# A pre-layernorm block on eight cores: layernorm through bf16 copies, and two weight loads per group moved from the up-projection's block into the down-projection's

## The diff under test

The cast chunks go straight into the layernorm's output tile in place of the two-chunk buffer `xbf`. In the second layernorm VectorE makes the casts, inside the attention's output loop, and ScalarE makes only the squares. The four broadcast banks are copied from PSUM to bf16 tiles in SBUF, and the subtraction and the multiplication take whole chunks of 1024 in place of halves; in the second layernorm the subtraction reads the bf16 chunk. In each group the resets and loads of the last two weight pairs move from the first block to the second, where the resets follow the evictions of output chunks 1 and 3.

```diff
+    bMb = sbA("bMb", [128, 1024], BF16)
+    bRb = sbA("bRb", [128, 1024], BF16)
...
         if with_bc:
             bcM0, bcM1, bcR0, bcR1 = PG0, PG1, PU0, PU1
+            sx0, sx1, sq0, sq1 = PM0, PM1, PD0, PD1
         else:
             bcM0, bcM1, bcR0, bcR1 = PM0, PM1, PD0, PD1
+            sx0, sx1, sq0, sq1 = PG0, PG1, PM0, PM1
...
                 for k in range(KC):
-                    if not xbf_on_s:
+                    if xbf_ready is not None:
+                        wt(t, "sV", xbf_ready(k))
+                    elif not xbf_on_s:
                         wt(t, "sV", tV0 + dt_bc + k + 1)
                     wt(t, "sS", tS0 + spc * (k + 1))
...
-                    t.matmul(PM0[0:1, :], ones128[:, :], xbf[:, par * T:par * T + 512],
+                    xb = out_tile[:, k * T:(k + 1) * T]
+                    t.matmul(sx0[0:1, :], ones128[:, :], xb[:, 0:512],
                              start=st, stop=sp)
...
-                if not xbf_on_s:
+                if not xbf_on_s and xbf_ready is None:
                     for k in range(KC):
                         for nm, vv in cast_wait(k):
                             wt(v, nm, vv)
-                        if k >= 2:
-                            wt(v, "sT", tT0 + dt_bc + k - 1)
-                        inc(v.tensor_copy(xbf[:, (k % 2) * T:(k % 2 + 1) * T],
+                        inc(v.tensor_copy(out_tile[:, k * T:(k + 1) * T],
                                           x_sb[:, k * T:(k + 1) * T]), "sV")
...
                 wt(v, "sT", tT0 + dt_bc + KC + 1)
+                v.tensor_copy(bMb[:, 0:512], bcM0[:, :])
+                v.tensor_copy(bMb[:, 512:1024], bcM1[:, :])
+                v.tensor_copy(bRb[:, 0:512], bcR0[:, :])
+                v.tensor_copy(bRb[:, 512:1024], bcR1[:, :])
+                v.drain()
                 for k in range(KC):
-                    for hh in range(2):
-                        xs = x_sb[:, k * T + hh * 512:k * T + (hh + 1) * 512]
-                        v.tensor_sub(tmpn[:, hh * 512:(hh + 1) * 512], xs,
-                                     (bcM0 if hh == 0 else bcM1)[:, :])
+                    xin_k = (out_tile[:, k * T:(k + 1) * T] if xbf_ready is not None
+                             else x_sb[:, k * T:(k + 1) * T])
+                    v.tensor_sub(tmpn[:, :], xin_k, bMb[:, :])
                     v.drain()
-                    for hh in range(2):
-                        os = out_tile[:, k * T + hh * 512:k * T + (hh + 1) * 512]
-                        v.tensor_mul(os, tmpn[:, hh * 512:(hh + 1) * 512],
-                                     (bcR0 if hh == 0 else bcR1)[:, :])
+                    v.tensor_mul(out_tile[:, k * T:(k + 1) * T], tmpn[:, :], bRb[:, :])
                     inc(v.drain(), "sV")
...
                     inc(v.scalar_tensor_tensor(xs, us, dv_sb[:, c:c + 1], xs,
                                                ALU.mult, ALU.add), "sV")
+                v.drain()
+                inc(v.tensor_copy(xln2[:, c * T:(c + 1) * T],
+                                  x_sb[:, c * T:(c + 1) * T]), "sV")
...
     ln2_nrm = emit_ln(xln2, with_bc=False,
-                      cast_wait=lambda k, b=p2v - 32: [("sV", b + 2 * k + 2)],
-                      xbf_on_s=True, t_pre_wait=("sV", p2v))
+                      cast_wait=lambda k: [("sV", p2b + 3 * k + 2)],
+                      xbf_ready=lambda k: p2b + 3 * k + 3)
...
-                for mp in range(8 * g + 4, min(8 * g + 12, MC)):
+                for mp in range(8 * g + 4, min(8 * g + 10, MC)):
                     wt(gp, "sPw", mp - 3)
...
-                        if hh == 1:
+                        if hh == 1 and ml < 6:
                             mp = m + 4
...
+            @blk.gpsimd
+            def _(gp):
+                for mp in range(8 * g + 10, min(8 * g + 12, MC)):
+                    wt(gp, "sPw", mp - 3)
+                    inc(gp.dma_start(wgbuf[:, (mp % 4) * D:(mp % 4 + 1) * D],
+                                     wg_d[mp, :, :], accum_op=ALU.add),
+                        f"sdG{mp % 4}", 16)
+                    inc(gp.dma_start(wubuf[:, (mp % 4) * D:(mp % 4 + 1) * D],
+                                     wu_d[mp, :, :], accum_op=ALU.add),
+                        f"sdW{mp % 4}", 16)
...
                         inc(v.scalar_tensor_tensor(xs, PD[sl % 2][:, :],
                                                    ds_sb[:, c:c + 1], xs,
                                                    ALU.mult, ALU.add), "sVd")
+                    if c in (1, 3):
+                        mp = 8 * g + 10 + (c - 1) // 2
+                        if mp < MC:
+                            for bb in (wgbuf, wubuf):
+                                for q2 in range(2):
+                                    v.tensor_max(
+                                        bb[:, (mp % 4) * D + q2 * (D // 2):
+                                           (mp % 4) * D + (q2 + 1) * (D // 2)],
+                                        negc[:, :], negc[:, :])
+                            inc(v.drain(), "sPw")
```

More of the change, by code:

```diff
@@ L153, in build_nc @@
     uln = sbA("uln", [128, KC * T], BF16)
-    xbf = sbA("xbf", [128, 2 * T], BF16)
     xsq = sbA("xsq", [128, 2 * T], BF16)
@@ L164, in build_nc, with emit_ln @@
         k5sd = sbA("k5sd", [32, 32], F32)
+    bMb = sbA("bMb", [128, 1024], BF16)
+    bRb = sbA("bRb", [128, 1024], BF16)
     mbf0 = sbA("mbf0", [128, 256], BF16)
     mbf1 = sbA("mbf1", [128, 256], BF16)
-    def emit_ln(out_tile, with_bc, cast_wait, xbf_on_s=False, t_pre_wait=None):
+    def emit_ln(out_tile, with_bc, cast_wait, xbf_on_s=False, t_pre_wait=None,
+                xbf_ready=None):
         tT0, tS0, tV0 = cnt["sT"], cnt["sS"], cnt["sV"]
         dt_bc = 1 if with_bc else 0
-        vc = 0 if xbf_on_s else KC
+        vc = 0 if (xbf_on_s or xbf_ready is not None) else KC
         spc = 2 if xbf_on_s else 1
@@ L200, in _ @@
                     st, sp = (k == 0), (k == KC - 1)
-                    t.matmul(PM0[0:1, :], ones128[:, :], xbf[:, par * T:par * T + 512],
+                    xb = out_tile[:, k * T:(k + 1) * T]
+                    t.matmul(sx0[0:1, :], ones128[:, :], xb[:, 0:512],
                              start=st, stop=sp)
-                    t.matmul(PM1[0:1, :], ones128[:, :], xbf[:, par * T + 512:par * T + 1024],
+                    t.matmul(sx1[0:1, :], ones128[:, :], xb[:, 512:1024],
                              start=st, stop=sp)
-                    t.matmul(PD0[0:1, :], ones128[:, :], xsq[:, par * T:par * T + 512],
+                    t.matmul(sq0[0:1, :], ones128[:, :], xsq[:, par * T:par * T + 512],
                              start=st, stop=sp)
-                    inc(t.matmul(PD1[0:1, :], ones128[:, :],
+                    inc(t.matmul(sq1[0:1, :], ones128[:, :],
                                  xsq[:, par * T + 512:par * T + 1024],
@@ L286, in _ @@
                             wt(v, nm, vv)
-                        if k >= 2:
-                            wt(v, "sT", tT0 + dt_bc + k - 1)
-                        inc(v.tensor_copy(xbf[:, (k % 2) * T:(k % 2 + 1) * T],
+                        inc(v.tensor_copy(out_tile[:, k * T:(k + 1) * T],
                                           x_sb[:, k * T:(k + 1) * T]), "sV")
                 wt(v, "sT", tT0 + dt_bc + KC)
[L292 to L295, removed]
+                v.tensor_scalar_mul(mean_sb[0:1, 0:512], sx0[0:1, :], INV_D)
+                v.tensor_scalar_mul(mean_sb[0:1, 512:1024], sx1[0:1, :], INV_D)
+                v.tensor_scalar_mul(var_sb[0:1, 0:512], sq0[0:1, :], INV_D)
+                v.tensor_scalar_mul(var_sb[0:1, 512:1024], sq1[0:1, :], INV_D)
                 v.drain()
@@ L375, in _ @@
                     if s_ >= 4:
-                        wt(t, "sV", tV0 + s_ - 3)
+                        cp, hp = (s_ - 4) // 2, (s_ - 4) % 2
+                        wt(t, "sV", tV0 + 3 * cp + hp + 1)
                     inc(t.matmul(ybanks[s_ % 4][:, :],
@@ L411, in _ @@
             wt(v, "sdA", 144)
+            tT0_ln2 = cnt["sT"]
             ybanks = (PU0, PU1, PD0, PD1)
@@ L430, in build_nc @@
     p2v = cnt["sV"]
+    p2b = p2v - 48
     ln2_nrm = emit_ln(xln2, with_bc=False,
-                      cast_wait=lambda k, b=p2v - 32: [("sV", b + 2 * k + 2)],
-                      xbf_on_s=True, t_pre_wait=("sV", p2v))
+                      cast_wait=lambda k: [("sV", p2b + 3 * k + 2)],
+                      xbf_ready=lambda k: p2b + 3 * k + 3)
     dump("xln2", xln2[:, :], [128, KC * T], BF16)
```

## The program it belongs to

```python
# D = 2048, state 256, rank 64, FFN width 8192, x: [1, 8192, 2048] fp32
x = x + attn(layernorm(x))
x = x + ffn(layernorm(x))

def attn(u):
    state = u @ W_b_rank @ W_b_state
    state = butterfly(state, A_factors)          # 8 levels, as one 256x256 matrix here
    return state @ W_c_rank @ W_c_model + D_vec * u

def ffn(h):                                      # 8-bit weights, zero point 128
    Wg, Wu, Wd = ((w - 128.0) * scale[:, None] for each weight)
    return (silu(h @ Wg.T) * (h @ Wu.T)) @ Wd.T
```

## The kernel as it stood

| | before |
|---|---|
| time, median of 3 runs (lowest to highest) | 1784.03 us (1782.26 to 1784.72) |
| profiled execution, its time and span | 1784.73 us, 1783.1 us |
| PE busy | 1432.1 us (80%) |
| VectorE (DVE) busy | 663.6 us (37%) |
| ScalarE (ACT) busy | 160.3 us (9%) |
| PE idle before L550, waiting for the block end at L444, 8 times | 90.7 us |
| PE idle at L480, waiting for the block end at L178, once | 45.0 us |
| ScalarE casts at L228, 16 | 16.4 us |
| loads of `wubuf`, 512 KB: from issue to landing, median | 7.0 us |
| period of an L563 eviction, two PSUM banks in turn | 1.73 us |

### Profiler output for the unedited kernel

The page is one execution under the profiler, slowest core; times in us unless marked ns, Lnnn a source line. Parts: engine busy times, 40 slices in busy tenths (PEclk is TensorE's granted clock), DMA queues, the critical chain, the costliest instruction groups (busy, mean ns, idle before and its releaser), DMA issues. The chain is left out here.

```text
span 1783.1 us, 16196 instructions; the slowest of 8 cores (1777.9 to 1783.1 us)
## 1 busy us (share of the span) xinstructions
PE 1432.1 (80%) x6370; PEld 629.1 (35%) x6370; DVE 663.6 (37%) x1007; ACT 160.3 (9%) x203; POOL 151.2 (8%) x166
## 2 busy tenths in 40 slices
PE   0414341997999799979997999899997999799993
PEld 0101010443444344434443444334443444344441
DVE  0474729322443244224422452235233522352131
ACT  0301250100010001100100001000000001001000
POOL 5000000110011101110111001100110011001000
PEclk9955585998999899989998999989998999899997
DMA  9100000743073306430553045403631273117105
GB/s 260 37 0 1 0 0 0 144 85 56 1 142 72 71 0 126 88 71 1 103 103 78 1 86 104 85 10 63 127 71 24 44 145 73 24 21 145 24 0 188
DMA packets 31816, 119.14 MB, mean 67 GB/s; under 512 B 2752, under 2 KB 2848, under 8 KB 31744
## 3 DMA queue, kind: packets, MB, share of 16 engines
q0 software_dynamic: 27520, 101.35, 28.9%
q1 hardware_dynamic: 4224, 16.78, 2.8%
HBM read 59.98 MB, written 8.39 MB: 38 GB/s over the span
## 5 line engine op out<-in xcount | busy, mean ns | idle before, releaser
L550 PE MATMUL PD<-h_sb,wd_grp 128*128 128x512 bf16 x2048 | 459.2, 388 | 90.7 <-PEq L444 90.7
L480 PE MATMUL PG<-xln,wgbuf 128*128 128x512 bf16 x2048 | 465.7, 381 | 56.8 <-PEq L178 45.0
L486 PE MATMUL PU<-xln,wubuf 128*128 128x512 bf16 x2048 | 462.9, 379 | 0.0
L550 PEld LDWEIGHTS PD<-h_sb,wd_grp 128*128 128x128 bf16 x2048 | 203.7, 100 | 346.3 <-issue 115.6
L563 DVE SCALAR_TENSOR_TENSOR x_sb<-PD,ds_sb,x_sb 128x512 f32<-128x512 f32 x256 | 192.2, 751 | 340.0 <-PE PD L550 340.0
L521 DVE SCALAR_TENSOR_TENSOR h_sb<-PU,us_sb,sg_sb 128x512 bf16<-128x512 f32 x128 | 96.1, 750 | 598.2 <-PE PU L486 596.1
L480 PEld LDWEIGHTS PG<-xln,wgbuf 128*128 128x128 bf16 x2048 | 200.6, 98 | 303.5 <-issue 65.3
L486 PEld LDWEIGHTS PU<-xln,wubuf 128*128 128x128 bf16 x2048 | 200.4, 98 | 241.6
L502 ACT ACTIVATE sg_sb<-PG,gs_sb 128x512 f32<-128x512 f32 x128 | 88.1, 689 | 736.0 <-PE PG L480 735.9
L456 POOL DMA_DIRECT2D wgbuf<-wg_d x60 | 51.3, 855 | 674.8 <-DVEq L535 674.8
L511 DVE TENSOR_TENSOR wd_grp<-negc 128x1024 bf16<-128x1024 bf16 x128 | 77.8, 683 | 3.1 <-PEq L537 2.7
(11 more groups left out here) (93 smaller groups left out, 298.0 us busy)
## 6 DMA issues: line engine op xcount, KB each, us to landing
wgbuf<-wg_d POOLq DMA_DIRECT2D x64, 512.0 KB, 5.0
wubuf<-wu_d POOLq DMA_DIRECT2D x64, 512.0 KB, 7.0
wd_grp<-wd_d POOLq DMA_DIRECT2D x16, 2048.0 KB, 17.9
x_sb<-u_in SPq DMA_DIRECT2D x4, 2048.0 KB, 26.3
out_d<-x_sb SPq DMA_DIRECT2D x4, 2048.0 KB, 16.6
wbr_sb<-wbr_d POOLq DMA_DIRECT2D x1, 256.0 KB, 9.6
wcm_sb<-wcm_d POOLq DMA_DIRECT2D x1, 256.0 KB, 13.5
wbs_sb<-wbs_d POOLq DMA_DIRECT2D x1, 32.0 KB, 10.6
```

The source lines that it names most:

```text
L480: mm = t.matmul(PG[par][:, :], wgbuf[:, (m % 4) * D + k * 128:(m % 4) * D + (k + 1) * 128], xln2[:, k * T + hh * 512:k * T + (hh + 1) * 51 ...
L486: mm = t.matmul(PU[par][:, :], wubuf[:, (m % 4) * D + k * 128:(m % 4) * D + (k + 1) * 128], xln2[:, k * T + hh * 512:k * T + (hh + 1) * 51 ...
L550: mm = t.matmul(PD[sl % 2][:, :], wd_grp[:, ml * D + c * 128:ml * D + (c + 1) * 128], h_sb[:, ml * T + hh * 512:ml * T + (hh + 1) * 512], ...
```

## On the chip

Faster: a run takes 5.8% less time than it did.

The kernel after takes 1681.98 us against 1784.99 us before (medians of ten executions each), a ratio of 0.9423 with a 95% interval of 0.9413 to 0.9433. That is 103 us less, where 104 us had been forecast.

What follows compares the result with a forecast made beforehand. PE was taken to set the feed-forward time except at block ends, which wait for the last weight loads to land. Idle -79, clock -13, stalls +14, layernorms -26 sum to -104 us: 1680 us, range 1664 to 1700.

Steps and rivals of the forecast that it cites:

- The idle at the block end: Feed-forward, before each down block: PE's eight idles, 90.7 us in all, each become 1.50 us, -78.7 us.
- PE's clock: Start of the down blocks: no half clock after the long idle, about 1.8 us in each of seven groups, -13 us.
- The resets between evictions: Down blocks: four resets hold DVE 2.5 us against two PE banks of 1.73 us; 1.0 us stall fourteen times, +14 us.
- The layernorms: Both serial layernorms, with the casts moved into the attention's output loop: together -26 us.
- The first normalization's idle: First layernorm: whole-chunk passes, the subtraction reading fp32 at about 1.21 us; -9 us.
- the second's part: Second normalization: from 2.76 to 1.55 us per chunk with whole bf16 chunks, -19 us, less 2.5 for copies.
- the second statistics: Second layernorm's statistics: ScalarE's sixteen casts leave, -12 us.
- the attention's output loop: Attention's output loop: DVE's new casts of 693 ns lengthen it by 12 us.
- The strongest way to the other side: Block end held by something other than the transfers and bf16 whole-chunk passes at 1.21 us: only stalls left, 1798 us.

## Looking back

### Why the prediction was right

The forecast was 1680 us and the kernel took 1681.98. The main cause of the gain is that the up-projection's block no longer ends with a wait for weight loads to land. Moving the two loads per group alone, with both layernorms as before, took the kernel from 1783.62 to 1704.31 us, -79.3 us; changing the layernorms alone took it to 1760.07 us, -23.6 us. Together that is the 103 us measured. Each mechanism of the forecast was borne out; that the sum came within 2 us is partly luck, since the clock gave about 3 us more than forecast and the layernorms 2 to 4 us less.

- **The idle at the block end, forecast -79 us: right.** The forecast read it from two groups of the kernel before: PE stood idle 13.20 us where a pair of loads had just been issued, and 1.50 us in the last group, which has none. After the change all eight idles come to 12.0 us, against 90.7: -78.7 us. That the landing was the holder was then shown: with the last pair of loads halved at the same place, the last load landed 2.56 us earlier on average over seven groups and PE's idle shrank by 2.57 us; with the loads moved but the resets left in the block, the idle was 4.0 us.
- **PE's clock, forecast -13 us: the cause right, the size low.** Behind the long idle PE's granted clock was 0.50, the lower of its two levels, 1.2 GHz, and the first eviction came 3.68 us after the first matmul; after 1.5 us of idle the clock stayed at 1.00 and it came after 2.00 us. The forecast put that at about 1.8 us in each of seven groups; its own two numbers give 1.68, or 11.8 us. The loss measured over the seven groups was 15.8 us, because in four of them the second eviction was late too, by 0.9 to 1.2 us. With -78.7 for the idle and +14.7 for the stalls this makes -79.8 us, against the 80.3 us by which the feed-forward part got shorter. The Trainium skill, page "TensorE: Matmul & The Clock Gate", section "What's actually happening", gives a half-rate clock to an array that has been idle; the traces agree with the level, 0.50 behind idles of 12.5 and 13.2 us.
- **The resets between evictions, forecast +14 us: right.** The forecast estimated a stall of 1.0 us fourteen times. Four resets in a row hold VectorE for 2.5 us while PE fills its two banks, and PE then waits 0.92 us, 14 times; each down block with resets takes 2.1 us longer than the one without, 14.7 us in seven groups. Spreading the resets, one behind each of eight evictions, removed every such wait and brought the kernel to 1666.63 us, 15 us below the change.
- **The layernorms, forecast -26 us: each term right within 1.2 us, the sum 2 to 4 us too large.** The first normalization's idle fell from 44.9 to 37.0 us (-7.9, forecast -9), the second's part from 59.9 to 43.7 us (-16.2, forecast -16.5 with the copies), the second statistics by 10.8 us (forecast 12), and the attention's output loop grew by 12.9 us (forecast 12): 0.80 us per chunk, a little more than the cast's 0.69. These four make -22.0 us, and with the layernorms changed alone the kernel gained 23.6. A bf16 chunk of 1024 takes 691 ns in the passes, the same chunk with one fp32 input 1225 ns, so the width of the operands sets the price here. The Trainium skill, page "VectorE: DVE Perf Modes", section "Mode 2×_1P — pack two bf16 into one 32-bit read", gives two results per cycle to 16-bit operands with step 1, two tensors included; the trace agrees in the main, at a ratio of 1.77 and not 2.
- **The strongest way to the other side, 1798 us**, wanted a block end held by something else and bf16 passes of 1.21 us. Both halves failed: the idle followed the landing, and the passes took 691 ns.

### What to carry to other kernels

Where a program is cut into blocks that all engines leave together, a DMA issued late in a block can be waited for at its end even if nobody needs its data yet, here for 11 us in each of seven blocks; compare a block end that has such a load with one that has none, and issue the load at the start of the next block. Beside the wait itself, a long gap costs a second time in PE's clock. Small work that is moved to VectorE behind a matmul stage should go in pieces that fit between two evictions: the eight resets per block cost 15 us over seven blocks in lots of four, and one at a time nothing that shows: the block took 55.52 us, as long as the one without resets.

### What the runs showed of the hardware

The clock's loss hardly shrank with the gap. With the block-end idle cut from 12.7 to 4.0 us, PE still came back slow (in group 0 0.55 of full clock in the first 3.7 us, 0.99 in the next 4.0), and each restart cost 1.7 to 2.5 us, against 1.6 to 2.9 behind the long idle: 14.8 us over seven groups against 15.8. After 1.5 us of idle, and after stalls of 0.9 us, the clock stayed at 1.00. So the step from 1.5 to 4.0 us of gap cost nearly as much again through the clock, 14.8 us beside 17.8 us of idle over seven groups. What happens between 1.5 and 4.0 us no run here shows.
